# The expert stage of a fused two-layer network, planned and run in two parts

## The edit

The 32 tiles are split into part 0 (tiles 0 to 19) and part 1 (tiles 20 to 31), each with its own ranks, token table, `x_rows`, `y_rows`, block order and padding: 47 and 31 blocks, 78 in all. Part 0 is planned by VectorE at steps 24 to 27 and 29 of the attention loop, and its first four gathers are issued at steps 30 and 31. TensorE starts block 0 ahead of the last two products of the attention (`turn_o`, `output` of tile 31). What is left of the router is spread over blocks 0 to 11, three blocks for each former step, and the ranks of the last eight tiles come in two groups of four tiles and no longer in four groups of two. The remaining 16 scatters run between the gathers of blocks 6 to 36. The plan of part 1 runs on VectorE in blocks 13 to 16, the rows of the results and the gate weights in blocks 17 and 18, and the order of part 1 in block 34. In blocks 0 to 11 all outputs go to one PSUM bank (`B7`), since the router holds `B6`, so an output waits until VectorE has read the one before it. The fetches of tiles 0 to 4 for the second layer are issued at blocks 58 to 66. `w1_copy` comes behind `y_evac` in VectorE's order.

```diff
@@ -36,17 +36,20 @@
 FC = DFF // P
 CT = 4
 CHUNKS = TILES // CT
-ROUTE_GROUPS = [(t, CT) for t in range(0, TILES - 2 * CT, CT)] + [(t, 2) for t in range(TILES - 2 * CT, TILES, 2)]
-NGROUPS = len(ROUTE_GROUPS)
+NGROUPS = TILES // CT
 PAIRED = 2 * TILES
-BLOCKS = PAIRED + EXPERTS - 1
-BCOLS = BLOCKS + BLOCKS % 2
+PARTS = [(0, 20), (20, 32)]
+PTILES = [t1 - t0 for t0, t1 in PARTS]
+PBLOCKS = [2 * n + EXPERTS - 1 for n in PTILES]
+PFIRST = [0, PBLOCKS[0]]
+PGROUP = [t0 // CT for t0, _ in PARTS]
+BLOCKS = sum(PBLOCKS)
 NX, NY, NF, NR = 4, 4, 6, 12
 CHOOSE_LAG, RANK_LAG, SEND_LAG, STORE_LAG = 2, 3, 4, 5
-BPE = TOKENS // P
-RCOLS = EXPERTS * BPE
+RCOLS = [EXPERTS * n for n in PTILES]
...
+PLAN_AT, ORDER_AT, GATHER_AT, TABLE_AT = 24, 29, 30, 30
+TAIL, TAIL_BLOCKS = range(TILES, TILES + RANK_LAG + 1), 3
+ROUTED = TAIL_BLOCKS * len(TAIL)
+SEND_A, SEND_B, TABLE_B, PLAN_B, FETCH_B = 6, 22, 32, 34, 58
+EARLY = NF - 1
...
+    return [t for t in [step - CT - SEND_LAG] if 0 <= t]
...
+        def y_bank(b):
+            return B7 if b < ROUTED else [B6, B7][b % 2]
...
+                def table_load(k):
+                    sp.wait_ge(s[f"id_sent{k}"], 16 * 2 * PTILES[k])
+                    sp.dma_start(id_table[:, RAT[k]:RAT[k] + RCOLS[k]], id_rows[k].rearrange("(p c) o -> p (c o)", p=P))\
+                        .then_inc(s["ids_loaded"], 16)
                 if l == 1:
                     for b in range(BLOCKS):
+                        if b % TAIL_BLOCKS == 0 and b // TAIL_BLOCKS < 2:
+                            x_store(TILES - 2 + b // TAIL_BLOCKS)
+                        if b == TABLE_B:
+                            table_load(1)
...
+                    if l == 0 and t == TABLE_AT:
+                        table_load(0)
...
             def fetch(t):
+                k = part_of(t)
                 if t == 0:
                     pool.wait_ge(s["y_slots"], 1)
-                    for b in range(BLOCKS - NY, BLOCKS):
+                if t == PARTS[k][0]:
+                    last = PFIRST[k] + PBLOCKS[k]
+                    for b in range(last - NY, last):
                         pool.wait_ge(s[f"y_stored{b % NY}"], 16 * (b // NY + 1))
                 later(pool, s["combined"], t + 1 - NF)
                 for c in range(2):
                     nc.gpsimd.indirect_dma_start(
-                        out=YG[t % NF][:, c, :], out_offset=None, in_=y_rows,
+                        out=YG[t % NF][:, c, :], out_offset=None, in_=y_rows[k],
...
+            def gather(b):
+                k = part_of_block(b)
+                if b == PFIRST[k]:
+                    pool.wait_ge(s["order_ready"], k + 1)
+                    for t in range(PARTS[k][1] - NR, PARTS[k][1]):
+                        pool.wait_ge(s[f"x_stored{t % NR}"], 16 * (t // NR + 1))
+                later(pool, s["xg_turned"], b + 1 - NX)
+                nc.gpsimd.indirect_dma_start(out=Xg[b % NX][:], out_offset=None, in_=x_rows[k],
+                                             in_offset=bass.IndirectOffsetOnAxis(ap=order[k][:, b - PFIRST[k]:b - PFIRST[k] + 1], axis=0))\
+                    .then_inc(s[f"xg_loaded{b % NX}"], 16)
...
+                        if tile.t >= GATHER_AT:
+                            for b in range(2 * (tile.t - GATHER_AT), 2 * (tile.t - GATHER_AT) + 2):
+                                gather(b)
...
-                    for at in range(TILES, TILES + SEND_LAG + 1):
-                        for t in sends_at(at):
-                            send(t)
-                    gather()
+                    for b in range(NX, BLOCKS):
+                        gather(b)
+                        for at, first_tile in ((SEND_A, TILES - 2 * CT), (SEND_B, TILES - CT)):
+                            n = (b - at) // 2
+                            if (b - at) % 2 == 0 and 0 <= n < 2 * CT:
+                                if n == 0:
+                                    pool.wait_ge(s["slots_ready"], first_tile // CT + 1)
+                                send_one(first_tile + n // 2, n % 2)
+                        if FETCH_B <= b < FETCH_B + 2 * EARLY and (b - FETCH_B) % 2 == 0:
+                            fetch((b - FETCH_B) // 2)
...
                     act.wait_ge(s["eb_ready"], 1)
                     x_evac(0)
                     x_evac(1)
+                    ot_evac(Tile(TILES // 2 - 1, 1))
                     relu_low(0)
                     for b in range(BLOCKS):
+                        if b == PFIRST[1] - 4:
+                            act.wait_ge(s["eb_ready"], 2)
                         if b + 2 < BLOCKS:
                             x_evac(b + 2)
                         if b + 1 < BLOCKS:
                             relu_low(b + 1)
+                        if b % TAIL_BLOCKS == 2 and b // TAIL_BLOCKS < 2:
+                            xrt_evac(TILES - 2 + b // TAIL_BLOCKS)
+                        if b == ROUTED + 1:
+                            act.wait_ge(s["dl_ready"], 1)
+                            nc.scalar.activation(el[:], dl[:], ACT.Exp).then_inc(s["el_ready"], 1)
...
+                        if b == 0:
+                            pe.wait_ge(s["x_updated"], TILES)
+                        if b == ROUTED:
+                            pe.wait_ge(s["rank_read"], NGROUPS)
+                            pe.wait_ge(s["lg_copied"], TILES)
+                        later(pe, s["y_evac"], b if b < ROUTED else b - 1)
                         for f in range(FC):
-                            mm = nc.tensor.matmul([B6, B7][b % 2][:, 0:D], HT[b % 2][:, f, :],
+                            mm = nc.tensor.matmul(y_bank(b)[:, 0:D], HT[b % 2][:, f, :],
...
                     load_expert(0)
+                    pe.wait_ge(s["pt_evac"], TILES * NG)
                     turn_x(0)
                     turn_x(1)
+                    pe.wait_ge(s["s_shifted"], TILES * NS)
                     hidden(0)
+                    turn_o(Tile(TILES // 2 - 1, 1))
+                    output(Tile(TILES // 2 - 1, 1))
                     for b in range(BLOCKS):
                         if b + 2 < BLOCKS:
                             turn_x(b + 2)
@@ -1149,6 +1196,11 @@
                             load_expert(b + 1)
                             hidden(b + 1)
                         outs(b, expert[b])
+                        at = TILES + b // TAIL_BLOCKS
+                        if at in TAIL and b % TAIL_BLOCKS == 0:
+                            routing(at)
+                        if at in TAIL and b % TAIL_BLOCKS == 1 and at - 2 < TILES:
+                            turn(at - 2)
...
+                    if l == 0 and 0 <= at - PLAN_AT < len(plan):
+                        plan[at - PLAN_AT](0)
+                    if l == 0 and at == ORDER_AT:
+                        plan_order(0)
+                expert = {}
+                def w1_copy(b):
+                    expert[b] = dve.value_load(eb[0:1, b:b + 1], min_val=0, max_val=EXPERTS - 1)
+                    later(dve, s["hid_done"], b - 1)
+                    nc.vector.tensor_copy(w1_now[b % 2][:], w1[:, bass.ds(expert[b] * DFF, DFF)]).then_inc(s["w1_copied"], 1)
+                def w1_first():
+                    dve.wait_ge(s["eb_ready"], 1)
+                    dve.wait_ge(s["w1_loaded"], 16 * EXPERTS)
+                    w1_copy(0)
+                    w1_copy(1)
...
+                def plan_count(k):
+                    nc.vector.memset(order[k][:], 0)
+                    dve.wait_ge(s["rank_read"], PARTS[k][1] // CT)
+                    route.link(nc.vector.tensor_tensor(cnt[:], carry[k][(PARTS[k][1] // CT) % 2][:], first_slot[k], ALU.subtract))
+                    route.link(nc.vector.tensor_scalar(nbi[:], cnt[:], float(P - 1), None, ALU.add))
+                    route.link(nc.vector.tensor_scalar(nbs[:], nbi[:], 7, None, ALU.logical_shift_right))
+                    route.link(nc.vector.tensor_copy(nbf[:], nbs[:]))
+                def plan_ends(k):
+                    route.link(nc.vector.tensor_tensor(ends2[:], nbf[:, None, :].to_broadcast([P, EXPERTS, EXPERTS]), upto, ALU.mult))
+                    route.link(nc.vector.tensor_reduce(ends[:], ends2[:], AX.X, ALU.add))
+                    nc.vector.tensor_tensor(starts[k][:], ends[0:1, :], nbf[0:1, :], ALU.subtract)
+                    route.link(nc.vector.tensor_tensor(base[k][:], ends[:], nbf[:], ALU.subtract))
+                def plan_passed(k):
+                    n = PBLOCKS[k]
+                    route.link(nc.vector.tensor_tensor(passed[:, 0:n, :], iota[0:1, 0:n, None].to_broadcast([1, n, EXPERTS]),
+                                                       ends[0:1, None, :].to_broadcast([1, n, EXPERTS]), ALU.is_ge))
+                def plan_experts(k):
+                    n = PBLOCKS[k]
+                    route.link(nc.vector.tensor_reduce(ebf[:, 0:n], passed[:, 0:n, :], AX.X, ALU.add))
+                    nc.vector.tensor_scalar(eb[:, PFIRST[k]:PFIRST[k] + n], ebf[:, 0:n], float(EXPERTS - 1), None, ALU.min)\
```

(118 more changed lines are left out.)

167 lines of the change are left out of this document (47 added, 120 removed).

## What the kernel has to compute

```python
def _L0_ffn_ref(x, W_router, b_router, W1, b1, W2, b2):
    flat_x = x.reshape(-1, D)                      # 4096 x 128
    logits = flat_x @ W_router + b_router          # 4096 x 8
    top_vals, top_idx = jax.lax.top_k(logits, 2)
    router_weights = softmax(logits with all but the two largest at -inf)
    for e in range(8):
        expert_mask = jnp.any(top_idx == e, axis=-1)
        h = jax.nn.relu(flat_x @ W1[e] + b1[e])    # 128 -> 512
        y = h @ W2[e] + b2[e]                      # 512 -> 128
        final_output = final_output + y * (router_weights[:, e] * expert_mask)[:, None]

x = x + tanh(g_xattn[0]) * _L0_xattn_ref(_layernorm(x), ctx_512, ctx_512, ...)
x = x + tanh(g_ffn[0])   * _L0_ffn_ref(_layernorm(x), ...)
x = x + tanh(g_xattn[1]) * _L1_xattn_ref(_layernorm(x), ctx_512, ...)
x = x + tanh(g_ffn[1])   * _L1_ffn_ref(_layernorm(x), ...)
```

## The kernel as it stood

| what | value |
|---|---|
| time, median of 3 runs | 801.73 us (801.56 to 808.94) |
| the profiled execution: time, and span of its slowest core | 800.57 us, 798.1 us (core 3) |
| spans of the cores of die 0 / of die 1 | 789.1 to 798.1 us / 766.3 to 771.4 us |
| busy in the span: PE, DVE, ACT, POOL | 681.6, 557.8, 434.1, 410.5 us |
| chain that ended last, by engine | PE 61%, DVE 16%, issue 8%, ACT 8% |
| gathers `Xg<-x_rows,order` | 71, from 277.6 to 409.2 us |
| busy PE, DVE, ACT, POOL and granted clock, 200 to 240 us | 36.42, 29.85, 28.02, 26.44 us of 40; 0.92 |
| the same, 260 to 280 us | 0.22, 9.14, 0.23, 11.02 us of 20; 0.50 |
| the same, 300 to 320 us | 20.00, 13.07, 9.55, 10.83 us of 20; 1.00 |
| the same, 425 to 432 us | 0.00, 1.18, 0.00, 4.31 us of 7; 0.71 |

### Its profile

How to read it: one execution, slowest core, us unless ns; L and a number is a source line. 1 busy time by engine, 2 the same in 40 slices (tenths; PEclk the granted TensorE clock), 3 DMA queues, 4 the chain that set the end, 5 groups by cost and what they waited for, 6 DMA issues and landing times.

```text
span 798.1 us, 21032 instructions; the slowest of 8 cores (766.3 to 798.1 us)
## 1 busy us (share of the span) xinstructions
PE 681.6 (85%) x6600; PEld 582.3 (73%) x6600; DVE 557.8 (70%) x2040; ACT 434.1 (54%) x1177; POOL 410.5 (51%) x666
## 2 busy tenths in 40 slices
PE   4999999999985089999994898998998999918988
PEld 2787877877774089999993677777777777706978
DVE  2778788788865456666653778787787886389762
ACT  2777777777862034444441667767777776111121
POOL 5333666766665555555535556666766642301521
PEclk9999999999987579999997999999999999856576
DMA  3212143220100023232261121221101100000000
GB/s 83 52 50 70 42 86 60 53 54 16 20 16 11 13 57 72 71 73 69 69 58 36 44 66 54 69 65 41 29 23 30 28 17 2 1 0 1 1 7 7
DMA packets 38402, 32.32 MB, mean 40 GB/s; under 512 B 8998, under 2 KB 32295, under 8 KB 38295
## 3 DMA queue, kind: packets, MB, share of 16 engines
q1 hardware_dynamic: 30930, 21.33, 10.8%
q0 software_dynamic: 6368, 8.89, 5.9%
q10 hardware_dynamic: 997, 0.77, 0.4%
HBM read 23.78 MB, written 7.18 MB: 39 GB/s over the span
## 4 chain that ended last, share of the span: by engine, by line
PE 61%; DVE 16%; issue 8%; ACT 8%; another core or an unknown queue 3%; DMA 2%; POOL 1%; SPq 0%; DVEq 0%; ACTq 0%; POOLq 0%
PE S L930 12%; PE S L1117 8%; PE B L1128 8%; ACT G L740 5%; PE PT L947 5%; DVE E L1367 3%; PE B L901 3%; PE B L1241 3%; PE PT L1241 3%; PE B L910 2%; DVE mx L1356 2%; PE B L911 2%; PE PT L944 2%; PE B L977 2%
## 5 line engine op out<-in xcount | busy, mean ns | idle before, releaser
L930 PE MATMUL S<-Kbd,G 128*128 128x308 f32 x512 | 164.8, 446 | 19.8 <-ACT G L740 16.8
L930 PEld LDWEIGHTS S<-Kbd,G 128*128 128x128 f32 x512 | 89.7, 195 | 45.7 <-ACT G L740 22.5
L740 ACT ACTIVATE G<-B,bqk 32x128 f32<-32x128 f32 x256 | 91.8, 359 | 54.2 <-PE B L920 48.3
L770 ACT ACTIVATE PTs<-PT 128x512 f32<-128x512 f32 (+1 forms) x192 | 95.2, 524 | 28.2 <-PE PT L947 26.1
L1367 DVE TENSOR_TENSOR E<-S,mx 128x512 f32<-128x512 f32 (+1 forms) x256 | 108.5, 466 | 0.2
L612 POOL DMA_INDIRECT Xg<-x_rows,order x71 | 72.6, 1022 | 66.4 <-PE PT L1106 56.3
L1356 DVE TENSOR_REDUCE mx<-S 128x8 f32<-128x616 f32 x128 | 100.0, 781 | 8.8 <-PE S L930 8.3
L571 POOL TENSOR_TENSOR Kbd<-KT,hmask 128x308 f32<-128x308 f32 x64 | 45.1, 704 | 92.8 <-ACT KT L720 92.3
L748 ACT ACTIVATE E<-E 128x616 f32<-128x616 f32 x128 | 85.2, 709 | 4.2 <-DVE E L1367 2.7
L969 PE MATMUL B<-Vbd,PTs 128*64 128x18 f32 x2048 | 80.5, 211 | 2.9 <-issue 2.9
L969 PEld LDWEIGHTS B<-Vbd,PTs 128*64 128x64 f32 x2048 | 71.4, 137 | 11.6 <-issue 4.3
(11 more groups left out here) (230 smaller groups left out, 1345.4 us busy)
## 6 DMA issues: line engine op xcount, KB each, us to landing
y_rows<-ysb SPq DMA_DIRECT2D x71, 64.0 KB
w<-in_w SPq DMA_DIRECT2D x16, 256.0 KB
ctxT<-in_ctxT SPq DMA_DIRECT2D x64, 58.0 KB
X<-in_x SPq DMA_DIRECT2D x8, 256.0 KB, 4.4
x_rows<-shared SPq DMA_DIRECT2D x32, 64.0 KB, 3.3
Xg<-x_rows,order POOLq DMA_INDIRECT x71
id_rows<-ids,row_u POOLq DMA_INDIRECT x64
YG<-y_rows,slot_i POOLq DMA_INDIRECT x64
```

The source lines that it names most:

```text
L740: cp = nc.scalar.activation(QZ[tile.par][rows, q, :], B6[rows, 0:P], ACT.Identity, bias=bqk[l][rows, 0:1])
L770: nc.scalar.activation(PTs[q][0:rows, 0:blocks, :], PTB[b][0:rows, 0:blocks * P].rearrange("p (h n) -> p h n", h=blocks), ACT.Copy).then_i ...
L930: mm = nc.tensor.matmul(SB[b][:, q % 2, 0:QH * LK], QZ[tile.par][:, q, :], Kbd[tile.par][:].rearrange("p h k -> p (h k)"), start=True, sto ...
```

## A guess before measuring

The prediction took TensorE to bound the expert stage, with idle gaps before and after it. Savings of 40 us less 29 us added gave a net 11 to 14 us faster: 789 us, range 777 to 798 us.

## Measured

New time over old: 1.0397, so slower.

| | kernel before | changed kernel |
|---|---|---|
| time, median | 805.34 us (801.56 to 809.3, 4 runs) | 843.71 us (833.92 to 856.91, 4 runs) |
| ratio, 95% interval | | 1.0397 (1.029 to 1.0505) |
| slower die, median of its cores (before: from runs beside the first experiments) | 796.3 us | 832.9 us |
| faster die, median of its cores (likewise) | 771.6 us | 788.1 us |
| granted clock, median of each die in the profile | 0.911, 0.913 | 0.923, 0.923 |

The account below looks back on a forecast made before the run.

Parts of the forecast that it names:

- a saving of 40 us: Whole kernel: first gap about 28 us, slow start 4, gap ahead of the second layer 6.5, better clock 2.
- added work of 29 us: Seven blocks 13.3 us, stalls 5, part 1's plan and order 4, router's matmuls 2.5, GpSimd 1, plan 0 3.
- GpSimd's issues: Blocks of the expert stage: two issues of about 1 us in a 1.90 us block, costing 1 us at the fetches.
- The order of a part: Expert blocks: TensorE waits perhaps 4 us at the plan and order of part 1, done by VectorE.
- the plan of part 0: Attention loop: plan 0 inside it delays the softmax by 3 us.
- The gap ahead of the blocks: Between attention and expert blocks: block 0 starts near 250 us instead of 280.6, saving about 28 us.
- a quick start: First expert blocks: eight matmuls spared the slow start, 1.06 us instead of 1.91, saving 4 us.
- The gap ahead of the second layer: After the blocks: early fetches leave 2.8 us of TensorE's 9.35 us idle, saving 6.5 us.
- The stalls of blocks 0 to 11: First twelve blocks: VectorE reads the single bank late, and TensorE waits perhaps 5 us.
- the router's matmuls: The router's own matmuls, added to TensorE's work, cost 2.5 us.
- The prediction's rival: Stalls in blocks 0 to 11 keep the clock low: 34 us over 20 blocks, about 823 us; slower by over 1%: 0.08.

## Review

### Why the prediction was wrong

The forecast was 789 us, from a saving of 40 us and added work of 29 us. The kernel took 843.71 us, 4% more than before (interval of the ratio 1.029 to 1.0505).

**The main cause.** The cores of one die set the time. They lost 36.6 us (796.3 to 832.9), and the other die's cores lost 16.5 us (771.6 to 788.1). What the slower die lost beyond that comes mainly from GpSimd: the change put 16 scatters and 10 fetches, all of them indirect DMAs, between the gathers of the blocks, and on that die each cost about 1 us. By the traces the other engines go on later with what TensorE made: beside two fetches ScalarE read a turned block 1.32 us after the turn's end on that die, and 0.04 us after it on the other. With 16 such scatters added to the kernel before, and nothing else changed, the slower die went from 796.3 to 813.0 us and the faster one stayed at 771.6. With the fetches alone moved behind the gathers, twelve blocks of the slower die took 23.0 us instead of 33.1. With the scatters alone left out, and plain row numbers gathered in the second part, the first 36 intervals between the blocks' outputs took 90.0 us on that die instead of 103.4. The part of the loss that both dies share comes, beside the seven added blocks, mostly from VectorE's plan and order of each part, 22.5 us where 7 were forecast.

With scatters and fetches both taken out of the blocks, the second part's order spread over eight blocks and plain row numbers gathered there, the time was 808.2 us, and the slower die stood at 801.0 us, 31.9 us lower. By the time of the blocks, 13.4 of these are the scatters', 10.1 the fetches' and 4.7 the order's, and 4 were not traced. The changed kernel was not timed beside these runs. Two runs, one without the scatters and one with nothing but the order spread, stand some 5 us lower on the slower die than their blocks account for, so its 832.9 us is perhaps that much too high for the comparison.

**The step that failed first: GpSimd's issues were costed at 1 us in all.** The prediction added up issue times, two of about 1 us in a block of 1.90, and found that they almost fit. On the faster die that was right: blocks with a scatter took 1.9 us. On the slower one they took 3.3 to 3.5 and 1.6 in turn, and beside fetches 4.7 and 1.6, together 13.4 and 10.1 us, though GpSimd was not the engine with too much to do: in the stage its gathers waited 69.9 us for TensorE. The trace of the kernel before had a sign: its core 3 (slower die) and core 7 (faster die) ran the same blocks in 133.8 and 133.1 us, with nothing between the gathers, but the attention of core 3, which has scatters back to back near its end, ended 10.6 us later (253.4 and 242.8 us), 8.2 us of them in its last four steps. That the scatters did this is not shown, as the granted clock differed there too (0.84 and 1.00 from 220 to 240 us). The prediction did not ask where the 25 us between the dies came from. They are not all in the attention: from the first turn of the second layer to the end, core 3 took 365.4 us and core 7 347.9.

The Trainium skill (Perfetto Trace Analysis, Per-instruction lifecycle: what the profiler-reported window actually captures) says that the window of a software-generated DMA is the making of its descriptors, not the transfer, and that the end of a matmul is an estimate. The trace agrees with the first: a fetch is shown as 0.94 us, while its rows land 2.6 us after its start (median, core 3 of the changed kernel). The second no run here shows; by it, it stays open whether TensorE's results came late or the signals of them.

**The order of a part was costed at 4 us together with its plan, and the plan of part 0 at 3 us.** Both terms were too small, on all cores. In the attention the step with the order of part 0 took 14.3 us instead of 6.3, and the plan's pieces added 1.4 us: 9.4 us for the 3. In the blocks the plan of part 1 added 3.9 us (26.7 us for twelve blocks, not 22.8). The eight register reads of the order take 4.43 us and the copies 2.31 us; the block that holds it (block 34) took 9.0 us instead of 1.9, and the three blocks from it on 14.9 instead of 5.7: 13.1 us for the 4. TensorE stood idle for 6.30 us there, and its next eight matmuls took 2.07 us, at the lower of its two clock levels (the granted clock from 336 to 350 us was 0.76). With the reads of part 0 spread over four steps, five steps together took 42.6 us against 41.7 in the changed kernel and 33.2 before: the attention has no room for them on VectorE.

**The gap ahead of the blocks.** Forecast were 28 us and 4 us for a quick start. From the last but one update of `X` to the first block's output it fell by 28.5 us on the slower die (43.5 to 14.9) and by 22.3 us on the faster one (37.4 to 15.1). The quick start did not come: the first hidden layer still ran at the lower clock (2.05 us for eight matmuls) and the gathers arrived late (a wait of 2.88 us). And the attention, longer by part 0's plan and order, took some of it back: that update came 4.7 and 9.1 us later. So the first output was read 23.8 and 13.2 us earlier.

**What no term held.** On the faster die the stage took 42.2 us more. Seven blocks are 13.3 of them, the first twelve intervals 3.8, the plan and the order of part 1 13.1. Most of the remaining 12 us lie in the intervals at blocks 43 to 45, 63 and 73 to 75, where TensorE waited for gathered rows (1.95 us in the one that ends with block 44's output and took 5.9). Why the rows came late there was not traced.

**What was right.** The block's pace is 1.9 us, so seven blocks cost 13.3 us. The gap ahead of the second layer shrank by 6.2 us (6.5 forecast), but not because of the fetches among the gathers: with them issued behind the last gather the gap is 3.0 us as well. The stalls of blocks 0 to 11 and the router's matmuls were put at 5 us and 2.5 us; on the faster die, with no harm from the scatters, these blocks took 3.8 us more (26.6 and 22.8). The prediction's rival, a clock that stays low through the first blocks, did not come about: the granted clock of the stage was 0.99 on core 3 from 262 to 315 us and 0.97 on core 5, of the slower die, from 265 to 337 us.

**What is left.** With scatters, fetches and the order's stall out of the blocks, the kernel still took 0.93% more than before (1.0051 to 1.0135), so the change would not have paid without them either. On that kernel's core 5, of the faster die, the blocks took 158.9 us, against 133.1 on core 7 of the kernel before, 13.3 of it the seven blocks and most of the rest the router's tail and the plan; the gaps gave back 18 us.

Not tried were spacing the scatters so that none follows a gather directly, and reading the starts on an engine with more room. So it is not shown that the harm lies in the issues standing back to back: it may also lie in the transfers that they start, as each run took out or put in both. Why one die suffers and the other does not, and why it was die 1 in the changed kernel's runs and die 0 in the rest, is open.

### What to carry to other kernels

When a program runs the same on all cores and one die is slower at the same clock, find the stretch and the kind of instruction in which they part before adding more of that kind: here indirect DMAs put between the gathers cost nothing on one die and about 1 us each on the other, and the slower die is the time. Work moved under a busy engine is paid in full on the engine that bounds the stage or feeds it, so cost register reads too (4.43 us for eight here), and ask what idle time does to the clock behind it. Splitting a stage to fill a gap adds padding (seven blocks, 13.3 us) that is certain, while the gap's worth shrinks by every latency that remains in it.

### What was not expected of the hardware

- Indirect DMAs issued with 0.27 us between them go with late consumers of TensorE's results, on one die alone: 1.32 us from the end of a turn to ScalarE's read of it instead of 0.04, and 2.80 us of waiting in one place. Sixteen scatters added between the gathers of the kernel before cost 16.7 us on the slower die and 0.0 on the faster.
- Eight register reads by VectorE took 4.43 us, 0.55 us each.
- With the 16 scatters left out, the second part's gathers read one row over and over, and both dies slowed down: blocks 49 to 72 took 74.9 us on a core of the faster die, where they take 48.1 us with the right rows, and as long with other differing rows.
